# Post-norm attention layer on 8 cores: 256-token groups replaced by 512-token groups with streamed loads and a fill queue

**Profile.** The page is one execution under the profiler, slowest core; times in us unless marked ns, Lnnn a source line. Parts: engine busy times, 40 slices in busy tenths (PEclk is TensorE's granted clock), DMA queues, the critical chain, the costliest instruction groups (busy, mean ns, idle before and its releaser), DMA issues.

```text
span 449.3 us, 6072 instructions; the slowest of 8 cores (442.0 to 449.3 us)
## 1 busy us (share of the span) xinstructions
PE 342.2 (76%) x2128; PEld 198.6 (44%) x2128; DVE 168.3 (37%) x400; ACT 137.7 (31%) x269; POOL 27.4 (6%) x44
## 2 busy tenths in 40 slices
PE   0003918689519999999999999989999999996450
PEld 0002803328304477438545844764386448442110
DVE  5000004131105642744366156327542752464323
ACT  0000602234701425325340723252335317241100
POOL 3001012100000010010001000000100000000000
PEclk9999976998869999999999999999999999998665
DMA  7999969992471482165246413841572431133002
GB/s 96 175 181 180 208 103 127 146 191 95 92 142 23 72 230 53 35 157 139 48 93 143 140 25 70 236 48 23 127 180 47 76 113 36 24 37 117 6 18 94
DMA packets 71168, 46.55 MB, mean 104 GB/s; under 512 B 59847, under 2 KB 59873, under 8 KB 71138
## 3 DMA queue, kind: packets, MB, share of 16 engines
q0 software_dynamic: 11952, 31.47, 31.8%
q1 hardware_dynamic: 59186, 14.70, 20.6%
HBM read 37.77 MB, written 8.39 MB: 103 GB/s over the span
## 4 chain that ended last, share of the span: by engine, by line
PE 58%; DMA 26%; ACT 4%; issue 4%; SPq 3%; DVE 3%; POOL 1%; DVEq 0%; ACTq 0%; POOLq 0%
PE pb L378 19%; PE pb L614 14%; PE pb L525 11%; PE pb L406 8%; DMA wv_sb<-wv 6%; DMA wq_sb<-wq 4%; DMA masku<-mask_scratch 3%; DMA sws_sb<-wf 3%; DMA ln1fm<-ln1bf 3%; SPq L336 2%; PE psc L453 2%; PE pb L530 2%; DMA x_bf<-x 2%; DMA probsT<-probsn 2%; PE psc L448 2%
## 5 line engine op out<-in xcount | busy, mean ns | idle before, releaser
L378 PE MATMUL pb<-x_fm,wq_sb 128*128 128x256 bf16 x512 | 60.2, 281 | 43.3 <-DMA x_fm<-x_bf 43.3
L614 PE MATMUL pb<-swt_sb,ln1fm 128*128 128x512 bf16 x256 | 64.8, 411 | 24.9 <-DMA ln1fm<-ln1bf 14.3
L378 PEld LDWEIGHTS pb<-x_fm,wq_sb 128*128 128x128 bf16 x512 | 50.9, 101 | 52.0 <-issue 44.9
L525 PE MATMUL pb<-wo_sb,ao_sb 128*128 128x512 bf16 x256 | 62.0, 386 | 0.5
L378 PE MATMUL pb<-x_fm,wk_sb 128*128 128x256 bf16 x512 | 59.1, 276 | 3.7 <-ACT k_fm L391 3.7
L406 PE MATMUL pb<-wv_sb,x_fm 128*128 128x512 bf16 x256 | 57.9, 385 | 0.0
L378 PEld LDWEIGHTS pb<-x_fm,wk_sb 128*128 128x128 bf16 x512 | 50.2, 99 | 11.1 <-issue 3.9
L391 ACT ACTIVATE q_fm<-pb,bcol 128x256 bf16<-128x256 f32 x64 | 26.7, 470 | 86.6 <-PE pb L378 86.6
L614 PEld LDWEIGHTS pb<-swt_sb,ln1fm 128*128 128x128 bf16 x256 | 25.8, 104 | 59.8 <-issue 37.3
L624 DVE SCALAR_TENSOR_TENSOR r<-pb,ln 128x512 f32<-128x512 f32 x32 | 21.5, 688 | 79.1 <-PE pb L614 79.1
L469 DVE TENSOR_REDUCE ssum<-probsn 128x8 f32<-128x1024 bf16 x16 | 19.5, 1220 | 76.7 <-ACT probsn L462 76.7
(11 more groups left out here) (84 smaller groups left out, 204.9 us busy)
## 6 DMA issues: line engine op xcount, KB each, us to landing
x_tm<-x POOLq DMA_DIRECT2D x8, 1024.0 KB, 6.6
y<-outb POOLq DMA_DIRECT2D x7, 1024.0 KB, 5.0
x_bf<-x POOLq DMA_DIRECT2D x8, 512.0 KB, 8.5
wq_sb<-wq POOLq DMA_DIRECT2D x1, 2048.0 KB, 20.0
wk_sb<-wk POOLq DMA_DIRECT2D x1, 2048.0 KB, 32.6
wv_sb<-wv POOLq DMA_DIRECT2D x1, 2048.0 KB, 25.0
wo_sb<-wo POOLq DMA_DIRECT2D x1, 2048.0 KB, 26.6
sws_sb<-wf POOLq DMA_DIRECT2D x8, 256.0 KB, 6.9
```

The costliest lines, as they stand in the source:

```text
L378: last = e.matmul(bank[:, mi * GTOK:(mi + 1) * GTOK], wt[:, kk * D + m * 128: kk * D + (m + 1) * 128], x_fm[:, slot * 2048 + kk * GTOK: sl ...
L525: e.matmul(bank[:, 0:512], ao[:, s * 1024 + kk * 128: s * 1024 + (kk + 1) * 128], wo[:, kk * D + hf * 512: kk * D + (hf + 1) * 512], start ...
L614: last = e.matmul(bank[:, 0:512], ln1fm[:, kk * GTOK + s * 128: kk * GTOK + (s + 1) * 128], swt[:, kk * D + hf * 512: kk * D + (hf + 1) * ...
```

**Old kernel.**

| what | value |
|---|---|
| median of 3 runs | 448.61 us (447.53 to 451.07) |
| span of the profiled execution | 449.3 us (slowest core; the others 442.0 to 445.1) |
| TensorE matmul busy | 342.2 us (76%), 2128 matmuls |
| VectorE / ScalarE / GpSimd busy | 168.3 / 137.7 / 27.4 us |
| first 40 us | TensorE busy 0.00 us, DMA share 1.00 |
| 40 to 80 us | TensorE busy 27.52 us, granted clock 0.83, DMA share 0.96 |
| 120 to 400 us | TensorE busy 262.48 of 280.00 us, clock 0.98, DMA share 0.43 |
| 152 to 193 us, one group | TensorE busy 40.09 of 41.00 us, clock 1.00 |
| 400 us to the end | TensorE busy 21.65 us, clock 0.70 |
| ScalarE Sign of 128x1024, each | 1055 ns, 8 of them |

**Task.**

```python
# per core: src [2048, 1024]; H = 8 heads of dk = 128; blocks of bs = 64 tokens
q = (src @ Wq + bq).reshape(B, nb, bs, H, dk)      # k and v likewise
scores = jnp.einsum('bnqhd,bnkhd->bhnqk', q, k) * dk ** (-0.5)
probs = jax.nn.softmax(scores, axis=-1)            # within a block of 64 tokens
out = jnp.einsum('bhnqk,bnkhd->bnqhd', probs, v).reshape(B, S, D)
x = layernorm(src + out @ Wo + bo)
x = layernorm(x + x @ sign(weight).T)
```

**Modification.** Groups become 512 tokens, loaded from a copy of x that the host has already turned feature-major, so no x transpose remains. The feed-forward weight arrives already transposed, is staged as float32 in two buffers, and is signed on ScalarE. Weights are loaded by 128-row chunks. The first group's Q, K and V run chunk by chunk into all eight PSUM banks; the remaining Q, K and V tiles form a queue of units of eight matmuls, from which the loop over sixteen 128-token tiles takes a few at a time. The scores of each 64-token block are matmuls of 64 stationary and 64 moving columns, both blocks of a tile in one bank, with no mask; a row maximum is subtracted before the exponential. The V bias is added when the attention output leaves PSUM, the output bias is added to x on GpSimd, and the norms use bn_stats. The first norm's scaling is folded into the second. The matmuls of the big products keep their number of columns.

```diff
-        def emit_scores_s(g, s):
-            def scfn(e, s=s):
-                last = None
-                for half in range(2):
-                    for hh in range(4):
-                        h = half * 4 + hh
-                        e.matmul(
-                            psc[:, h * 128:(h + 1) * 128],
...
-GTOK = 256
-NSUB = 2
+GT = 4
+GTOK = GT * TOK
...
+NXR = 6
+NSTG = 2
+NV = 6
...
+        stg = sb("stg", [128, NSTG * D], F32)
...
+        def bank():
+            i = rot[0] % 7
+            rot[0] += 1
+            return i
+        def load_x(g, k0, k1):
+            s = g % 2
+            P.stage("gp", lambda e: e.dma_start(
+                x_fm[:, s * NK * GTOK + k0 * GTOK: s * NK * GTOK + k1 * GTOK].rearrange(
+                    "p (k t) -> p k t", k=k1 - k0), xp_h[g, :, k0:k1, :]),
+                writes=Bxfm[s][k0:k1])
+        def load_w(n, k):
+            P.stage("gp", lambda e: e.dma_start(
+                w_sb[n][:, k * D:(k + 1) * D], w_h[n][k * 128:(k + 1) * 128, :]),
+                writes=[Bw[n][k]])
+        def load_wf(k):
+            s = k % NSTG
+            P.stage("sp", lambda e: e.dma_start(
+                stg[:, s * D:(s + 1) * D], w_h["wft"][k * 128:(k + 1) * 128, :]),
+                writes=[Bstg[s]])
+            P.stage("act", lambda e: e.activation(
+                swt[:, k * D:(k + 1) * D], stg[:, s * D:(s + 1) * D], AF.Sign),
+                reads=[Bstg[s]], writes=[Bswt[k]])
+        def load_xr(t):
+            s = t % NXR
+            P.stage("gp", lambda e: e.dma_start(
+                xr[:, s * D:(s + 1) * D], x_h[t * TOK:(t + 1) * TOK, :]),
+                writes=[Bxr[s]])
...
+        def qk_stream(n, g):
+            for k in range(NK):
+                for m in range(8):
+                    P.stage("pe", lambda e, k=k, m=m: qk_mm(e, n, g, m, k, m),
+                            reads=[Bw[n][k], Bxfm[g % 2][k]], writes=[Bpb[m]])
+            for m in range(8):
+                qk_evict(n, g, m, m, "dve" if m % 2 else "act")
+        def qk_slice(u):
+            g, r = divmod(u, 16)
+            n, m = ("wq", "wk")[r // 8], r % 8
+            i = bank()
+            def mm(e):
+                last = None
+                for k in range(NK):
+                    last = qk_mm(e, n, g, m, k, i)
+                return last
+            P.stage("pe", mm, reads=Bw[n] + Bxfm[g % 2], writes=[Bpb[i]])
+            qk_evict(n, g, m, i, "act")
...
+        def scores(t):
+            off = ((t // GT) % 2) * H * GTOK + (t % GT) * TOK
+            def mm(e):
+                last = None
+                for h in range(H):
+                    for b in range(2):
+                        o = off + h * GTOK + b * BS
+                        last = e.matmul(
+                            pb[SB][b * BS:(b + 1) * BS, h * BS:(h + 1) * BS],
+                            q_fm[:, o:o + BS], k_fm[:, o:o + BS],
+                            start=True, stop=True)
+                return last
+            g = (t // GT) % 2
+            P.stage("pe", mm, reads=[Bq[g], Bk[g]], writes=[Bpb[SB]])
+        def softmax_a(t):
+            src = pb[SB][:, :].rearrange("p (h k) -> p h k", h=H)
+            P.stage("dve", lambda e: e.reduce_max(smx[:, 0:H], src, axis=AX.X),
+                    reads=[Bpb[SB]], writes=[Bmx])
+            P.stage("dve", lambda e: e.tensor_tensor(
+                sms[:, :].rearrange("p (h k) -> p h k", h=H), src,
+                smx[:, 0:H].unsqueeze(2).broadcast_to([128, H, BS]), ALU.subtract),
+                reads=[Bpb[SB], Bmx], writes=[Bsms])
+            P.stage("act", lambda e: e.activation(
+                pex[:, :], sms[:, :], AF.Exp, scale=SCALE),
+                reads=[Bsms], writes=[Bpex])
+        def softmax_b(t):
+            s = t % 2
+            P.stage("dve", lambda e: e.reduce_sum(
+                ssum[:, :], pex[:, :].rearrange("p (h k) -> p h k", h=H), axis=AX.X),
+                reads=[Bpex], writes=[Bssum])
+            P.stage("dve", lambda e: e.reciprocal(rden[:, :], ssum[:, :]),
+                    reads=[Bssum], writes=[Brden])
+            for b in range(2):
+                r = slice(b * BS, (b + 1) * BS)
+                P.stage("dve", lambda e, r=r, b=b: e.tensor_tensor(
+                    pn[r, s * D:(s + 1) * D].rearrange(
+                        "p (h k) -> p h k", h=H)[:, :, b * BS:(b + 1) * BS],
+                    pex[r, :].rearrange("p (h k) -> p h k", h=H),
+                    rden[r, :].unsqueeze(2).broadcast_to([BS, H, BS]), ALU.mult),
+                    reads=[Bpex, Brden], writes=[Bpn[s]])
+            P.stage("sp", lambda e: e.dma_start(
+                pT[:, s * D:(s + 1) * D].rearrange("p (h q) -> p h q", h=H),
+                pn[:, s * D:(s + 1) * D].rearrange("p (h k) -> p h k", h=H),
+                transpose=True), reads=[Bpn[s]], writes=[BpT[s]])
...
+        def ln1(t):
...
+            P.stage("act", lambda e: e.activation(
+                cbf[:, s * D:(s + 1) * D], xr[:, xs * D:(xs + 1) * D],
+                AF.Identity, bias=ngm1[:, f:f + 1], scale=1.0),
+                reads=[Bxr[xs], Bng1[f]], writes=[Bcbf[s]])
+            c = t % 3
+            P.stage("sp", lambda e: e.dma_start(
+                cfm[:, c * D:(c + 1) * D].rearrange("p (c f) -> p c f", c=8),
+                cbf[:, s * D:(s + 1) * D].rearrange("p (c f) -> p c f", c=8),
+                transpose=True), reads=[Bcbf[s]], writes=[Bcfm[c]])
...
+        P.stage("dve", lambda e: e.memset(pn[:, :], 0.0), writes=Bpn)
+        for k in range(NK):
+            load_x(0, k, k + 1)
+            load_w("wq", k)
+        for k in range(NK):
+            load_w("wk", k)
+        for k in range(NK):
+            load_w("wv", k)
+        load_x(1, 0, 4)
+        load_x(1, 4, 8)
+        for k in range(NK):
+            load_w("wo", k)
+        qk_stream("wq", 0)
+        qk_stream("wk", 0)
+        v_stream(0)
+        load_x(2, 0, 8)
+        load_xr(0)
+        load_xr(1)
+        scores(0)
+        softmax_a(0)
+        units = [("q", u) for u in range(16, 32)]
+        units += [("v", t, hf) for t in range(4, 8) for hf in range(2)]
+        units += [("q", u) for u in range(32, 48)]
+        units += [("v", t, hf) for t in range(8, 12) for hf in range(2)]
+        units += [("q", u) for u in range(48, 64)]
+        units += [("v", t, hf) for t in range(12, 16) for hf in range(2)]
+        units.reverse()
+        done = {("q", u) for u in range(16)}
+        done |= {("v", t, hf) for t in range(GT) for hf in range(2)}
...
+        fill(1)
+        softmax_b(0)
+        fill(3)
+        for k in range(NK):
+            load_wf(k)
+        add_bo(0)
+        fill(4)
+        quota = [5] * 11 + [2] * 5
+        for it in range(NT):
+            if it + 2 < NT:
+                load_xr(it + 2)
+            if it + 1 < NT:
+                add_bo(it + 1)
+                assert all(("q", (it + 1) // GT * 16 + r) in done for r in range(16))
+                scores(it + 1)
+                softmax_a(it + 1)
+            n = quota[it]
+            fill(1)
+            assert ("v", it, 0) in done and ("v", it, 1) in done
+            pv(it)
+            if it + 1 < NT:
+                softmax_b(it + 1)
+            if it >= 2:
+                ffn(it - 2, 0)
+                ffn(it - 2, 1)
+                ln2(it - 2)
+            else:
+                fill(1)
+            oproj(it)
+            ln1(it)
+            fill(n - 1)
+        for t in (NT - 2, NT - 1):
+            ffn(t, 0)
+            ffn(t, 1)
+            ln2(t)
```

More of the change, by code:

```diff
@@ L15, with __init__ @@
 D = 1024
-NCH = 8
+NK = 8
 H = 8
-GTOK = 256
-NG = S // GTOK
-NSUB = 2
+BS = 64
+TOK = 128
+NT = S // TOK
+GT = 4
+GTOK = GT * TOK
+NG = NT // GT
 SCALE = float(D // H) ** -0.5
 EPS = 1e-5
[L23 to L28, removed]
+NDMA = 8
+COMPUTE = ("pe", "act", "dve", "pool")
+QUEUES = ("sp", "gp")
+ENGINES = ("pe", "act", "dve", "pool", "sp")
+HOME = {"sp": "sp", "gp": "pool"}
+DMASEMS = tuple(f"{q}{i}" for q in QUEUES for i in range(NDMA))
+SEMS = COMPUTE + DMASEMS
+NXR = 6
+NSTG = 2
+NV = 6
 class Buf:
-    __slots__ = ("w", "readers", "waw")
-    def __init__(self, waw=False):
+    __slots__ = ("w", "readers")
+    def __init__(self):
         self.w = None
         self.readers = {}
-        self.waw = waw
 class Plan:
@@ L74, in stage @@
[L74 to L77, removed]
+            s2, v = tag
+            if s2 == "pe" and eng == "pe":
+                return
+            if self.floor[eng].get(s2, 0) < v:
+                waits[s2] = max(waits.get(s2, 0), v)
         for b in reads:
-            need(b.w, selfwait=True)
+            need(b.w)
         for b in writes:
-            need(b.w, selfwait=b.waw)
-            for e2, v in b.readers.items():
-                need((e2, v), selfwait=True)
@@ L84, in stage @@
[L84 to L92, removed]
+            need(b.w)
+            for tag in b.readers.items():
+                need(tag)
+        if dma and self.cnt[sem]:
```

(122 more changed lines are left out.)

804 lines of the change are left out of this document (143 added, 661 removed).

**Outcome.** The edit saved 10.2% of the run time.

The new kernel takes 404.7 us (median of 4 runs, 401.62 to 405.68), the kernel before 449.17 us (median of 4, 447.53 to 451.07). The ratio is 0.8979, with a 95% interval from 0.8924 to 0.9034 (the two medians alone give 0.901). The forecast was 366 us, in a range of 350 to 394 us.

The account below looks back on a forecast made before the run. TensorE was taken to bound the steady part, loads the head: 54 us plus 266 us of remaining matmuls, 320 us; plus 19 for Signs, 6 dependencies, 6 last tiles, 5 clock, 10 tail: 366 us, range 350 to 394.

Parts of the forecast that it names:

- The steady part is bound by TensorE, and the dropped matmuls count: Steady part: TensorE bounds it; without mask and bias-row matmuls it needs 19.3 us per 128 tokens against 20.5.
- About 309 us of matmuls: TensorE's total: 284 us of big products, about 15 us of scores, 10 us of products with V.
- The first group's Q, K and V end about 5 us behind Wv, at 54 us: Head: streamed, the first group's 43 us of matmuls end at 54 us, when the second x chunk lands.
- The 23 us for x and Wq: Head: x and Wq are loaded by 23 us, before Wk and Wv, which take 25 us together.
- Nineteen microseconds lost to the Signs, and five to the clock: Eight Signs ahead of later evictions on ScalarE cost 19 us; a lower clock after idle spells costs 5 us.
- a block of 32 us, of which free PSUM banks hide 13: Signs on ScalarE: four rounds of a 6.9 us landing plus a Sign, about 32 us; seven free banks hide some 13.
- Six for the thin last tiles, ten for the tail: End of the kernel: the thinner last tiles cost 6 us, the tail of norm and store 10 us.
- Late serialization, the way to lose: Every tile: in-order queues make TensorE stand for a 6.9 us landing, 26 us a tile, 470 us; chance of slower 0.03.

**Why the prediction was wrong: the right direction, a head 23 us too short and an end 15 us too short.**

The kernel became faster because its first stretch lost a chain of load waits. With 256 of the 1280 big matmuls (in units of 512 columns) done, the new kernel is at 93.4 us and the kernel before at 152.8 us (called the equal work below). The rest does not gain: the new kernel needs 309.2 us for it, the old one 296.5 us. Two runs give terms of that size: the matmuls that the change drops would cost 9.1 us, and a block of Sign activations on ScalarE costs 23.2 us. The forecast of 366 us, 38.7 us too low, had the mechanism and mis-sized terms of the sum.

**What gained the 59 us.** Four things in a row account for 42 of them, shown by adding three to the kernel before and taking the fourth from the new one. Loading x feature-major from the host, alone in the old kernel, gained nothing that counts (447.9 us, ratio 0.9956): the first product came at 22.6 instead of 41.4 us, and the wait for the mask grew from 9.8 to 22.3 us. With the sign matrix turned by the host too, it took 435.9 us. With the mask fetched first and the second x behind Wv on top, it took 422.7 us. That order alone, with the transposes kept, made the old kernel slower (456.7 us): the transposing DMAs of x then landed at 53.3 us. From the other side, the new kernel took 418.4 us when its first products waited for whole weights instead of 128-row chunks: chunks give 14 us. In the median of the eight cores the equal work was done at 150.5 us in the kernel before, at 147.0, 134.5 and 122.6 us with the three steps added, at 105.3 us in the new kernel with whole weights and at 91.5 us in the new kernel. The 17 us between 122.6 and 105.3 us belong to the tiling with its order, by subtraction. One part is measured: the 256-token order needs Wo in its first group and stood 9 to 10 us for it on six cores and 17 to 18 us on two. The new kernel shows no wait for Wo; it has queued Q, K and V units that need only weights which have landed. What splits the rest was not run.

**"The steady part is bound by TensorE, and the dropped matmuls count."** Right. With four matmuls of 512 columns put back into each tile the kernel took 413.8 us, 9.1 us more than 404.7, and a middle tile went from 17.47 to 18.33 us, by the whole 0.88 us.

**"About 309 us of matmuls."** About 8 us too much from the first scores on. The scores had been priced between 0.04 and 0.083 us each. They take 0.44 us for 16, 0.028 us each, 7 us in all instead of 15.

**"The first group's Q, K and V end about 5 us behind Wv, at 54 us."** This is the largest error: its scores begin at 77.4 us, 23 us later. Two steps failed, by about 10 and 13 us. The 23 us for x and Wq came from the kernel before, where x is 256 tokens; with 512 tokens they are all there at 32.8 us (the first product of the run that waits for all of them). Wv ends as much later: its last chunk was issued at 45.9 us and, at the 12.2 us of such a load, landed at about 58 us by estimate, not 48. How much of these 10 us is the doubled x, the smaller transfers or the bias row fetched 128 times was not separated. And behind that, TensorE and not Wv set the pace, with no wait for Wv: Q ends at 34.1 us, then 7.1 us of hand-over, 14.1 us for 57 products of K, 5.6 us of hand-over, 14.5 us for 57 of V, and 2.1 us for the last eviction. The products ran at a mean granted clock of 0.88 and 0.87 between idle spells, so they took 0.25 us each, not 0.22. In a hand-over all eight banks are full, and the evictions of ScalarE and VectorE alternate though they write different columns, since the program tracks all writes of Q (and of K) with one object, on which both wait. With one object for each engine the kernel took 399.1 us, and its scores began at 65.9 us.

**"Nineteen microseconds lost to the Signs, and five to the clock."** Right in cause, and in size partly by luck. The Signs wait in ScalarE's order for their chunks, and all evictions stand behind them. The forecast had a block of 32 us, of which free PSUM banks hide 13. The block took 27 us (87.4 to 114.35 us), and TensorE worked on through 9 of them: both terms were 4 to 5 us too large, and their difference came out. TensorE stood 18.9 us and then ran 8 matmuls in 3.57 instead of 1.89 us, at a granted clock of 0.50. With the Signs spread over the first two tiles the kernel took 381.5 us, 23.2 us less, and the first tile 20.7 instead of 41.7 us. Not the Signs' doing is a further wait of 4.4 us in that tile, with 16 matmuls in 5.24 instead of 3.61 us behind it: with the Signs spread they were still 4.1 and 5.30 us. The forecast had no term of its own for it. There ScalarE runs eight evictions of the attention output ahead of the one that TensorE waits for. The stall explains what the new kernel gives back, but not the miss of the forecast, which had it in its sum.

**"Six for the thin last tiles, ten for the tail."** About 31 us instead of 16: 4 in the late tiles, where it had six, and 27 behind them, where it had ten. A 512-token group must have all its Q and K before its first scores, so few units are left for the last five tiles. Tiles 11 to 13 take 39.3 us where their matmuls need 35. From the last scores to the end 52 us pass for 25 us of matmuls. In that stretch TensorE waits 4.4 us for ScalarE, which ends its eight evictions of the attention output at 370.4 us, and 3.4 us for the last transposing DMA. It runs two of its last three sets of 16 matmuls in 6.0 and 6.4 us instead of 3.6, at a mean clock of 0.66 from 370 us on, and is finished 12.7 us before the end. Neither TensorE nor VectorE paces the late tiles by its total. Four more matmuls per tile left the last two intervals at 13.5 us (the one before grew from 12.2 to 13.1), and without VectorE's row maximum they shrank by 1 us in all, while the kernel took 399.1 us. What remains is the ring through the in-order engines: output projection, residual and statistics on VectorE, the centred copy on ScalarE, V and exponential behind it, eight evictions of the attention output in 3.65 us, and the next output projection. That ring is read from the trace; it was not cut by a run.

**Late serialization, the way to lose.** The middle tiles at 17.5 us show nothing of it. The ring appears only where the queue of units runs dry.

The ledger from 366 us to the profiled 402.6 us: head +23, matmuls -8, Sign stall, the other waits and the low clock up to the second tile +8, middle tiles -2, late tiles and end +15, each rounded. The steps that failed are thus the head, priced at 54 us for a measured 77.4, and the end, priced at ten for a measured 27; the way in which the kernel gains was right.

**What to carry to other kernels.**

When loads set the head, look for the whole series of waits before pricing one: taking away the first one here (x transposes, 18.8 us earlier) gained nothing, and three together gained 26 us. A block of work that waits for DMAs must not stand in the order of the engine that empties PSUM; place such operations one by one, at the pace of the loads. A queue of independent matmuls hides latency only while it lasts, so price the stretch after it by the chain through the other engines, and take its clock from the old kernel's own end (0.70 there).

**What the runs showed of the hardware.**

Small and transposing DMAs took far longer beside heavy loads. In the kernel before, a 0.5 KB fetch of the mask issued at 49.0 us, with Wo's 2 MB under way, took 15.3 us. A fetch of 2.0 KB on the same queue, issued at 64.9 us when Wo had landed, took 1.6 us. The transposing DMAs of x were issued at 8.95 us and landed at 41.4 us; in the run with the load order alone they took 31.3 us, again under the weight loads. Those of the second x took 7.4 us at 93.5 us, when the weights had landed. So size does not explain the time. What the queue does is not separated: the mask fetch moved from GpSimd's queue to SyncE's took 5.6 us instead of 15.3, but it was also issued 40 us earlier, beside another load. The Trainium skill, "DMA: Bandwidth & Descriptors", section "Issuing engines are not separate DMA queues", says that DMAs of all issuing engines run on the same 16 DMA engines and interleave. By that rule moving a fetch to another queue buys only its issue time; no run here tests it.

The chain of waits and the DMA issues of the kernel before, for comparison:

```profile
48.99 15.30 DMA masku<-mask_scratch
...
93.51 7.37 DMA x_fm<-x_bf
...
maskv<-mask_scratch POOLq DMA_DIRECT2D x1, 2.0 KB, 1.6
```

The scores of 64 stationary and 64 moving columns were cheaper than expected: 16 in 0.44 us at full clock, 0.028 us each, against 0.083 us for one of 128 by 128. The Trainium skill, "TensorE: Matmul & The Clock Gate", section "Back-to-back issue gap", gives about 25 ns as the floor for 1 to 64 columns. The trace agrees with that within 3 ns.
